# Attention scores from three 32-row products per head instead of one 96-row product

## The diff under test

The stacks and their DMAs are gone. The scores of four units (the four heads of a chunk, one 128-row tile) are made together: three terms by four heads, twelve products of 32 rows each, read straight from the split q and k, where head j lies in partitions 32j to 32j+31. The four heads write four PSUM banks. The split parts are held twice. The bank of the weighted v is given up: its products take a turn in the two projection banks. VectorE takes four units one after the other at every fourth slot, the ring of probabilities grows from 6 to 10 tiles, and the tables of slots are set anew, with 22 copies of transposed tiles on VectorE and 42 on ScalarE instead of 28 and 36.

```diff
-RING = 6
+RING = 10
+S_BANKS = 4
+SCORE_AT = -3
...
-COPIES_BY_VECTOR = (1, 2, 4)
-LAST_COPIES_BY_VECTOR = (1, 3, 5, 8, 9, 10, 11, 13, 14, 15)
+COPIES_BY_VECTOR = ((2, 3, 4), (0, 1, 3, 5), (0,), (0, 1, 4, 5), (0, 1), (0, 1), (1, 4))
+LAST_COPIES_BY_VECTOR = (1, 2, 8, 9, 10, 13)
...
-        s_ps = ps("s_ps", [P, AHEAD + 1, N])
+        s_ps = ps("s_ps", [P, S_BANKS, N])
         t_ps = ps("t_ps", [P, 2, N])
-        o_ps = ps("o_ps", [P, N])
         proj_ps = ps("proj_ps", [P, 2, N])
...
-            def make_scores(g):
-                s, c, nt, j = unit(g)
+            def make_scores(group):
+
+                g = group * PER
+                s, c, nt, _ = unit(g)
                 n = s * CHUNKS + c
                 if nt == 0:
 
-                    pe.wait_ge(stack_in[j], (n + 1) * STACK_DMAS * 16)
-                if g > AHEAD:
-
-                    pe.wait_ge(neg_a, g - AHEAD)
-                stack = qk_stack[n % 2]
-                nc.tensor.matmul(s_ps[:, g % (AHEAD + 1), :], stack[:, 0, j, nt * P:(nt + 1) * P], stack[:, 1, j, :],
-                                 start=True, stop=True).then_inc(scores, 1)
+                    pe.wait_ge(q_lo_done, n + 1)
+                    pe.wait_ge(k_lo_done, n + 1)
+                if group:
+
+                    pe.wait_ge(neg_a, g)
+                terms = (("q_hi", "k_hi"), ("q_hi", "k_lo"), ("q_lo", "k_hi"))
+                for i, (q, k) in enumerate(terms):
+                    for j in range(PER):
+                        head = slice(j * HD, (j + 1) * HD)
+                        mm = nc.tensor.matmul(s_ps[:, (g + j) % S_BANKS, :], part_of(n, q)[head, nt * P:(nt + 1) * P],
+                                              part_of(n, k)[head, :], start=(i == 0), stop=(i == len(terms) - 1))
+                mm.then_inc(scores, 1)
...
-                if 0 <= slot + AHEAD < SLOTS:
-                    make_scores(slot + AHEAD)
+                if slot == FIRST_SLOT:
+                    make_scores(0)
+                elif (slot - SCORE_AT) % PER == 0 and PER <= slot - SCORE_AT < SLOTS:
+                    make_scores((slot - SCORE_AT) // PER)
...
-                if slot < SLOTS:
-                    add_adj_and_max(slot)
+                if slot % PER == 0 and slot < SLOTS:
+                    for g in range(slot, slot + PER):
+                        add_adj_and_max(g)
```

More of the change, by code:

```diff
@@ L31 @@
 COPY_LAG = 4
-RING = 6
+RING = 10
+S_BANKS = 4
+SCORE_AT = -3
 FIRST_SLOT = -AHEAD - 1
-BLOCK_LAGS = (4, 3, 4, 4, 3, 2, 1, 1)
-COPIES_BY_VECTOR = (1, 2, 4)
-LAST_COPIES_BY_VECTOR = (1, 3, 5, 8, 9, 10, 11, 13, 14, 15)
-QK_PLAN = {(0, 1): ((-1, (2, 2, 2, 5, 1), 4, 4), (3, (4, 8), 5, 7)),
[6 rows of a table removed]
-V_PLAN = {(0, 1): (-3, (8,), 0),
[6 rows of a table removed]
-O_PLAN = {(0, 0): (82, (2, 0, 2, 1, 0, 7), 88),
[3 rows of a table removed]
[L63 to L80, removed]
@@ L82 @@
-KEEP_AT = 11
+BLOCK_LAGS = (5, 5, 5, 4, 3, 3, 2, 1)
+COPIES_BY_VECTOR = ((2, 3, 4), (0, 1, 3, 5), (0,), (0, 1, 4, 5), (0, 1), (0, 1), (1, 4))
+LAST_COPIES_BY_VECTOR = (1, 2, 8, 9, 10, 13)
+QK_PLAN = {(0, 1): ((-2, (6, 3, 0, 0, 3), 3, 4), (4, (10, 2), 6, 6)),
[6 rows of a table added]
+V_PLAN = {(0, 1): (-3, (6, 2), 0),
+          (0, 2): (5, (1, 9, 2), 8),
+          (0, 3): (7, (8, 0, 4), 10),
+          (1, 0): (22, (7, 1, 4), 25),
+          (1, 1): (25, (6, 2, 1, 0, 0, 0, 3), 32),
+          (1, 2): (35, (8, 4), 37),
+          (1, 3): (47, (2, 2, 3, 5), 51)}
@@ new lines @@
+O_PLAN = {(0, 0): (76, (6, 1, 2, 0, 3), 81),
+          (0, 1): (81, (11, 0, 0, 1), 85),
+          (0, 2): (86, (3, 1, 8), 89),
+          (0, 3): (89, (8, 0, 0, 0, 1, 1, 0, 2), 97)}
+LAST_O_PLAN = {0: (120, 120, 126, 132),
+               1: (121, 121, 124, 132),
+               2: (128, 129, 129, 137),
+               3: (128, 130, 135, 138),
+               4: (124, 131, 139, 140)}
+NORM_PLAN = ((10, 13), (10, 14), (12, 14), (12, 17))
+HT_PLAN = ((16, 16, 17), (18, 18, 21), (18, 18, 21), (19, 22, 23))
@@ L84 @@
+WEIGH_BLOCKS_AT, WEIGH_AT, WEIGH_LAST_AT = 14, 6, 7
+WEIGH_LAST_BLOCKS_AT = 10
+FINISH_AT = {'invert': 1, 'spread': 6, 'copy': 9, 'normalise': 10, 'round': 11}
+FINISH_LAST_AT = {'invert': 1, 'spread': 5, 'copy': 6, 'normalise': 7, 'round': 8, 'split': 10}
+FINISH_LAST_BLOCKS_AT = {'invert': 1, 'spread': 4, 'copy': 6, 'normalise': 10, 'round': 11, 'split': 13}
+ROUND_WO_AT = (55, 68, 72, 76)
+KEEP_AT = 14
 WARM_UP = 11
@@ L88 @@
 V_ORDER = ((0, 0), (0, 1), (1, 0), (1, 1), (0, 2), (0, 3), (1, 2), (1, 3), (2, 0), (2, 1), (2, 2), (2, 3))
-FIRST_BY_ACT = (3,)
 def graph_attention(nc, x, adj, wq, wk, wv, wo, out):
@@ L106, in graph_attention @@
     HALF_SCALE = 0.5 * float(D) ** -0.5
-    STACK_DMAS = 3
     BLOCK = 32
@@ L128, in graph_attention @@
         wo_stage = sb("wo_stage", [P, WO_STAGES, D])
-        qk_stack = [sb(f"qk_stack{i}", [3 * HD, 2, PER, N], F32R) for i in range(2)]
-        qk_parts = sb("qk_parts", [P, 4, N], F32R)
-        q_lo, q_hi, k_hi, k_lo = (qk_parts[:, i, :] for i in range(4))
+        qk_parts = sb("qk_parts", [P, 2, 4, N], F32R)
         q_raw = sb("q_raw", [P, N])
@@ L180, in graph_attention @@
         resid_in = [sem(f"resid_in{nt}") for nt in range(NT)]
-        stack_in = [sem(f"stack_in{j}") for j in range(PER)]
         w_first_hi = {k: sem(f"w{k}_first_hi") for k in "qk"}
@@ L234, in f, with part_of @@
             return ap.bitcast(F32)
+        def part_of(n, name):
+            return qk_parts[:, n % 2, ("q_lo", "q_hi", "k_hi", "k_lo").index(name), :]
         def staged(k, first, last):
@@ L299, in copied_by_act @@
         def copied_by_act(g):
-            return g % CU - HALF not in COPIES_BY_VECTOR if g // CU < last else g % CU not in LAST_COPIES_BY_VECTOR
+            return g % CU - HALF not in COPIES_BY_VECTOR[g // CU] if g // CU < last else g % CU not in LAST_COPIES_BY_VECTOR
         def last_copies(g):
@@ L334, in graph_attention @@
         planned += [(LAST_O_PLAN[nt][0], ("o", 1, nt)) for nt in range(2)]
+        planned += [(n * CU + end * PER - 1 + weigh_offset(n, first), ("w", *divmod(n, CHUNKS)))
+                    for n, first, end in weighs if first and n < last]
         products = [tile for _, tile in sorted(planned)]
@@ L342, in bank_freed @@
                 return {"q": q_copied, "k": k_copied}[kind], 4 * s + i
-            done = {"h": hT_lo_done, "v": v_copied, "o": out_done}[kind]
+            done = {"h": hT_lo_done, "v": v_copied, "o": out_done, "w": oT_done}[kind]
             return done, 4 * s + i + 1
@@ L365, in o_bank, with pv_bank @@
             _, first, end = out_tile(s, i)
-            bank = s_ps[:, late_unit(i) % (AHEAD + 1), :] if s == B - 1 and i >= 2 else proj_bank("o", s, i)
+            bank = s_ps[:, late_unit(i) % S_BANKS, :] if s == B - 1 and i >= 2 else proj_bank("o", s, i)
             return bank[:, first:end]
+        def pv_bank(n):
+            return s_ps[:, (SLOTS - len(last_out_tiles) + 1) % S_BANKS, :] if n == last else proj_bank("w", *divmod(n, CHUNKS))
         def share(slots, slot):
@@ L432, in exchange @@
                                 exchanged[r], 16)
[L434 to L447, removed]
             def load_residual(s, nt):
@@ L472, in _ @@
             load_qk("q", wq, 1, CHUNKS, w_in["q"])
+            load_adj(0, 0)
+            load_qk("k", wk, 1, CHUNKS, w_in["k"])
+            load_wo(0)
+            load_adj(0, 3)
+            load_adj(0, 1)
             sp.wait_ge(hT_made, NT)
             load_x(1, 1)
-            load_qk("k", wk, 1, CHUNKS, w_in["k"])
-            load_adj(0, 0)
-            fill_stack(0, 0)
+            load_x(1, 2)
             load_adj(0, 2)
-            load_adj(0, 1)
-            load_adj(0, 3)
             load_x(1, 3)
-            load_x(1, 2)
             load_x(1, 0)
-            fill_stack(0, 1)
             exchange(0)
-            load_wo(0)
-            fill_stack(0, 2)
+            load_wo(1)
             exchange(1)
-            fill_stack(0, 3)
             exchange(2)
             load_adj(1, 0)
-            fill_stack(1, 0)
-            load_wo(1)
+            load_adj(1, 1)
+            load_adj(1, 2)
             exchange(3)
-            load_adj(1, 1)
+            load_wo(2)
+            load_wo(3)
+            load_residual(0, 0)
             load_adj(1, 3)
-            fill_stack(1, 1)
-            load_adj(1, 2)
-            load_wo(2)
             exchange(4)
-            load_residual(0, 0)
-            load_wo(3)
-            fill_stack(1, 2)
             load_residual(0, 2)
             load_residual(0, 1)
+            load_residual(0, 3)
             exchange(5)
+            store(0, 2)
+            store(0, 3)
+            load_residual(1, 2)
             store(0, 0)
-            fill_stack(1, 3)
+            store(0, 1)
+            load_residual(1, 3)
             exchange(6)
-            store(0, 2)
-            load_residual(0, 3)
-            store(0, 3)
+            load_residual(1, 0)
             exchange(7)
```

(42 more changed lines are left out.)

## The program it belongs to

```python
h = jnp.maximum(_layernorm(x, axis=-1), 0.0)
q, k, v = split_heads(h @ Wq.T), split_heads(h @ Wk.T), split_heads(h @ Wv.T)
a = jnp.einsum('bhnd,bhmd->bhnm', q, k) * D ** (-0.5) + 2 * adj
a = jnp.where(jnp.any(a != 0, axis=-1, keepdims=True), a, -jnp.inf)
p = jax.nn.softmax(a, axis=-1)
p = jnp.where(jnp.isnan(p), 0.0, p)
o = jnp.einsum('bhnm,bhmd->bhnd', p, v)
out = x + o.transpose(0, 2, 1, 3).reshape(B, N, D) @ Wo.T
```

## Where the time went without the edit

| | before |
|---|---|
| time, median of 3 runs | 217.77 us (217.37 to 221.57) |
| the profiled execution's own time | 217.76 us |
| its span on the slowest core | 215.9 us (210.9 to 215.9 over the cores) |
| PE busy | 200.8 us (93%) |
| VectorE busy | 173.0 us (80%) |
| ScalarE busy | 147.9 us (69%) |
| GpSimd busy | 104.2 us (48%) |
| score products, 128 of them, busy | 55.7 us |
| DMA `qk_stack<-qk_parts`, issues on the SyncE queue | 93, 128 KB each, 2.5 us to landing |

### Its profile

The page is one execution under the profiler, slowest core; times in us unless marked ns, Lnnn a source line. Parts: engine busy times, 40 slices in busy tenths (PEclk is TensorE's granted clock), DMA queues, the critical chain, the costliest instruction groups (busy, mean ns, idle before and its releaser), DMA issues.

```text
span 215.9 us, 4643 instructions; the slowest of 8 cores (210.9 to 215.9 us)
## 1 busy us (share of the span) xinstructions
PE 200.8 (93%) x1464; PEld 154.6 (72%) x1464; DVE 173.0 (80%) x425; ACT 147.9 (69%) x355; POOL 104.2 (48%) x139
## 2 busy tenths in 40 slices
PE   7899679999969999999999998999999978989994
PEld 7897558878856688688768774785787656557773
DVE  3666327899897979997995789899999999999173
ACT  2346327474796699697969697999689788957120
POOL 2350231518931783089206875994595094038400
PEclk9999979999999999999999999999999999999999
DMA  5899993088885287757687996698997678229734
GB/s 147 258 171 272 246 235 133 5 192 204 197 205 129 50 196 172 172 134 160 158 183 199 232 239 164 150 221 214 243 226 182 159 177 215 75 49 207 206 107 168
DMA packets 18504, 38.06 MB, mean 176 GB/s; under 512 B 3760, under 2 KB 4016, under 8 KB 18480
## 3 DMA queue, kind: packets, MB, share of 16 engines
q1 hardware_dynamic: 18240, 37.37, 70.6%
q10 hardware_dynamic: 240, 0.39, 0.8%
HBM read 10.49 MB, written 2.10 MB: 58 GB/s over the span
## 4 chain that ended last, share of the span: by engine, by line
PE 60%; DMA 9%; SPq 9%; DVE 8%; POOL 5%; issue 4%; ACT 2%; DVEq 0%; POOLq 0%
PE proj_ps L530 13%; PE o_ps L673 12%; PE s_ps L627 10%; PE t_ps L635 8%; PE proj_ps L578 6%; SPq L446 5%; PE proj_ps L602 5%; DMA qk_stack<-qk_parts 4%; DVE ring L788 3%; SPq L431 3%; PE s_ps L544 3%; DMA rows<-in_x 3%; DVE turned L800 2%; DMA swapped<-turned 2%; POOL swapped L1097 2%
## 5 line engine op out<-in xcount | busy, mean ns | idle before, releaser
L951 ACT ACTIVATE ring<-ring,neg_max 128x512 f32<-128x512 f32 x128 | 91.9, 720 | 26.3 <-DVE neg_max L788 25.9
L788 DVE CUSTOM_DVE_ANT_0 ring<-s_ps,adj_sb 128x512 f32<-128x512 f32 x128 | 83.6, 676 | 13.4 <-PE s_ps L627 13.1
L627 PE MATMUL s_ps<-qk_stack 96*128 96x512 f32 x128 | 55.7, 454 | 4.3 <-DMA qk_stack<-qk_parts 2.8
L800 DVE STREAM_TRANSPOSE turned<-ring 128x512 f32<-128x512 f32 x64 | 41.6, 688 | 0.0
L635 PE MATMUL t_ps<-ident,ring 128*128 128x128 f32 x256 | 38.8, 274 | 1.8 <-ACT pT L957 1.6
L635 PEld LDWEIGHTS t_ps<-ident,ring 128*128 128x128 f32 x256 | 30.8, 141 | 11.1 <-issue 2.8
L1097 POOL COPY swapped<-turned 32x1024 f32<-32x1024 f32 x32 | 33.5, 1047 | 3.3 <-POOL wq_lo L1072 0.5
L627 PEld LDWEIGHTS s_ps<-qk_stack 96*128 96x128 f32 x128 | 23.8, 191 | 12.5 <-DVE neg_max L788 3.8
L805 DVE COPY pT<-t_ps 128x512 f32<-128x512 f32 x28 | 19.3, 690 | 11.4 <-PE t_ps L635 10.7
L951 ACT ACTIVATION_READ_ACCUMULATOR ring<-ring,neg_max 128x1 f32 x128 | 24.6, 192 | 0.0
L957 ACT ACTIVATE pT<-t_ps 128x512 f32<-128x512 f32 x36 | 21.0, 582 | 1.1 <-PE t_ps L635 1.1
(11 more groups left out here) (110 smaller groups left out, 376.1 us busy)
## 6 DMA issues: line engine op xcount, KB each, us to landing
swapped<-turned SPq DMA_DIRECT2D x96, 128.0 KB, 2.3
qk_stack<-qk_parts SPq DMA_DIRECT2D x93, 128.0 KB, 2.5
rows<-in_x SPq DMA_DIRECT2D x8, 256.0 KB, 5.8
adj_sb<-in_adj SPq DMA_DIRECT2D x8, 256.0 KB, 4.4
v_first<-in_x SPq DMA_DIRECT2D x8, 256.0 KB, 3.2
out<-v_first SPq DMA_DIRECT2D x7, 256.0 KB, 2.3
turned<-in_wv SPq DMA_DIRECT2D x2, 512.0 KB, 5.6
wo_stage<-in_wo SPq DMA_DIRECT2D x4, 256.0 KB, 4.2
```

Of the source, the lines that this page charges most:

```text
L627: nc.tensor.matmul(s_ps[:, g % (AHEAD + 1), :], stack[:, 0, j, nt * P:(nt + 1) * P], stack[:, 1, j, :], start=True, stop=True).then_inc(sc ...
L788: nc.vector.tensor_tensor_reduce(ring[:, g % RING, :], s_ps[:, g % (AHEAD + 1), :], adj_sb[:, nt, :], -2.0, 3e38, ALU.add, ALU.min, neg_ma ...
L800: nc.vector.transpose(turned_by_unit[:, u], ring[:, g % RING, :]).then_inc(blocks_T, 1)
L951: nc.scalar.activation(ring[:, g % RING, :], ring[:, g % RING, :], ACT.Exp, bias=neg_max[:, g % UNITS:g % UNITS + 1], scale=-1.0, accum_ou ...
```

## Timing with the edit

Slower: a run takes 2.6% more time than it did.

The kernel after takes 223.70 us (median of 4 runs, 222.83 to 224.35), before took 219.07 us over the runs it shared with it. The ratio is 1.0256 with a 95% interval of 1.0203 to 1.0308: slower by 2.6%.

The account below looks back on a forecast made before the run. TensorE was taken to bound the kernel from about 28 us on, with VectorE fuller only near 190 us. Sum: 217.8 - 2.9 (score groups) - 2.8 (first stack's wait), late stretch zero, = 212.1 us; range 205 to 220 us.

Parts of the forecast that it names:

- TensorE bounds the middle, so the change is worth what it takes from its stream: From about 28 us on: TensorE busy without a gap in the middle, only near 190 us is VectorE fuller.
- A group of twelve costs 0.83 us instead of the 0.92 us of four, 2.9 us saved: Scores: row groups side by side, estimate between 0.69 and 0.92 us a group; 32 groups save 2.9 us.
- The wait for the first stack goes: 2.8 us: Start of the kernel: TensorE idles 2.76 us for the first stack, and that wait goes, saving 2.8 us.
- Fewer DMAs and copies help late, units in fours take as much: zero: Late stretch, VectorE 96% busy: relief from DMAs and six copies offset by units in fours and v's shared banks; zero.
- The rival, row groups in turn, 277 us: Scores: row groups don't overlap, a group costs 1.84 us more, 59 us over 32 groups; slower in general given 0.13.

Follow-up runs that it names:

- by threes: Kernel before without stacks, four copies of the split parts, units bunched by threes in three score banks, ring of 10 tiles: 225.90 us, ratio 1.0219.

## Review

### Why the prediction was wrong

I forecast 212.1 us, 2.6% faster, and measured was 223.7 us, 2.6% slower (1.020 to 1.031) and outside my range of 205 to 220. The main cause: four units are made together so that four row groups can be used, and the schedule in fours that this takes (four banks filled and emptied at once, v's products in the projection banks, tables and loads dealt around that) cost 4.7 us, where I had put nothing. With four 96-row products in the kernel after, so that the shape of before was back but the fours stayed, it took 220.9 us; without the stacks but with units one by one, in the banks and slots of before and with four copies of the split q and k, 216.2 us (both leave the low-part terms out). The second cause: the 32-row products, forecast to save 2.9 us, added 2.8 us (220.9 to 223.7 us). Taking the stacks away had brought 1.6 us from the 217.8 us of before, 1 to 2% by the runs of before beside it. These steps add up, 217.8 - 1.6 + 4.7 + 2.8 = 223.7 us; as before itself lay between 217.8 and 219.5 us, each is good to about 1 us. That bunching alone can cost this much was measured too: the kernel without stacks took 216.2 us one by one and 225.9 us by threes, and TensorE's waits for VectorE to empty the banks rose from 0.9 to 9.1 us on one core.

Point by point:

- **TensorE bounds the middle, so the change is worth what it takes from its stream.** Held as a way of counting. From the first score to the last block turn (VectorE's 64th transpose, behind which the last exchange by DMA starts) TensorE's stream, the distances from one product's start to the next without idle time, grew from 157.1 to 163.6 us and its idle time from 6.3 to 9.1 us, which is the 9.5 us that this part grew; from that turn to the end it was 23.6 us before and 23.7 us after.
- **A group of twelve costs 0.83 us instead of the 0.92 us of four, 2.9 us saved.** The 0.92 us was right, the 0.83 us too low, and the group was counted alone, without its borders. The row groups do run side by side: twelve products hand over after 0.90 us. Twelve times the 0.23 us of one is 2.76 us, so this is 3.07 times as fast as in turn. The Trainium skill's page TensorE: Matmul & The Clock Gate, section Measured speedup vs the span model, has 3.07 times for four 32-row products, and the trace agrees. At 28 of the 32 places, compared at full clock with the run that has four 96-row products there, the group is 0.08 us shorter in itself (0.90 us against 0.98), but the distances ahead of it are 0.10 us longer (0.26 against 0.16) and that of the product behind it 0.08 us longer (0.27 against 0.19): 1.44 us against 1.32. Over 32 groups this is 3.6 us more, and the time grew by 2.8 us, where I had it fall by 2.9 us. Behind a projection a group started after 0.32 us, mostly, where a 96-row product did after 0.23, and behind transposes after 0.20 us instead of 0.03. The Trainium skill's page TensorEngine Tiling (Array Packing), section Key Properties, says that a change of tiling mode drains TensorE; the trace fits that with those later starts, though no row shows the draining itself.
  Over the whole way the stream at full clock rose by 3.9 us, from 156.9 us (before, six cores) to 160.8 us (after with four copies of the split parts, three cores). Of this, 1.9 us is eight more projections that come before the last block turn. Counted by kind, scores have 8.5 us less of it (37.1 to 28.6 us) and transposes 7.5 us more, but that is no price of either: a score product that starts 0.03 us behind a transpose has 0.31 us to the next product, and behind a projection 0.23 us, so part of what before's scores seem to take belongs to the transposes ahead of them.
- **The wait for the first stack goes: 2.8 us.** The wait was real but on one core: 2.76 us on core 4, which I had read, and 0 to 0.77 us on the seven others. The first score did come 3.0 us sooner (26.5 to 23.4 us), because the new order puts it ahead of 13 of v's products: with the stacks out and the old order it came at 26.2 us. And TensorE was full there, so the gain was gone at the start of chunk 1 (the 17th unit, 52.6 us in both). What removing the stacks is worth, 1.6 us instead of 2.8, came later, mostly in chunk 4, where GpSimd had waited for a stack DMA ahead of its splits (10.9 us on core 4): with them out, and four copies, chunk 5 (the 81st unit) began at 137.2 us instead of 139.4 us.
- **Fewer DMAs and copies help late, units in fours take as much: zero.** This term had no number behind it, and it failed by 4.7 us; with the group's 5.7 us (2.9 saved against 2.8 added) and the 1.2 us of the stacks it makes the 11.6 us between forecast and measurement. From 180 to 200 us TensorE was idle 3.9 us instead of 2.1 us, and VectorE, at 90%, was not full. The loss isn't only late: against the kernel without stacks and one by one, the one with four 96-row products in fours was 1.3 us ahead at the start of chunk 4 (115.9 us against 117.2), 2.7 us behind at that of chunk 5, and 5.5 us behind at the last block turn (193.2 us against 187.7).
- **The clock** was not in the forecast. At 1.2 GHz (0.5 of full) for stretches of 3.4 us, two or three on seven of the eight cores between 169 and 194 us, where in the profile of before three cores had one such stretch each, none after 138 us. Windows of after around two of them, 2 us each (busy us and count of PE, PEld, DVE, ACT, POOL, then granted clock, DMA share, GB/s):

```profile
170.00:172.00 2.00, 0.72 (x13) 0.49 (x12) 2.00 (x8) 2.00 (x5) 1.92 (x3) 1.00 0.80 163
172.00:174.00 2.00, 2.00 (x20) 1.04 (x16) 2.00 (x4) 2.00 (x7) 0.28 (x1) 0.58 0.99 370
...
180.00:182.00 2.00, 0.18 (x5) 0.21 (x8) 2.00 (x7) 2.00 (x6) 1.75 (x2) 1.00 0.96 217
182.00:184.00 2.00, 2.00 (x18) 1.54 (x18) 1.24 (x4) 1.06 (x5) 1.89 (x3) 0.64 0.90 203
```

  Ahead of each TensorE was busy 0.72 and 0.18 of 2 us, waiting for VectorE to empty four banks; in the same part of before the windows from 176 and 180 us have it busy 1.25 and 1.14 us, and the clock stayed at 1.00. With four copies of the parts in the kernel after, cores without such stretches were 0.3 to 1.8 us faster over the last 77 us than cores with two or three, so the clock can be only a part of the 4.7 us. That the longer waits bring the clock down fits these rows and isn't shown. Other rows speak against it as the whole account: in the kernel after with four copies, core 0's TensorE stood still for 2 us and its clock stayed at 1.00 to the end of the kernel:

```profile
175.00:177.00 2.00, 0.00 (x0) 0.00 (x0) 2.00 (x8) 1.84 (x4) 1.14 (x1) 1.00 0.57 131
```

  With four 128-row products the idle time was longer (10.4 us) and the low part shorter (3.2 us), and by threes it was 12.6 us with the clock at 1.00 on four cores throughout.
- **The rival, row groups in turn, 277 us,** did not come about: a group would have taken 2.76 us.

A further cause was tested and ruled out for the kernel after. Stacks had also been buffers: once copied, the split parts were free. With two copies of the parts and no stacks GpSimd waits 29 us in all for scores, and in the kernel before with only the stacks taken out this made 232.5 us. In the kernel after, four copies in place of two changed the time by 0.3 us (223.4 against 223.7 us, from two runs), so its tables hide these waits.

Open is how the 4.7 us divide between bunching itself, v's products in the projection banks, the new tables and order of loads, and the clock. With four 128-row products, units one by one took 231.2 us with the tables of after, against 221.9 us in fours, so tables and bunching belong together; the tables of before with shared banks weren't run. A kernel with 32-row products and tables searched anew wasn't tried.

### What to carry to other kernels

Price a packed matmul by what stands at its borders: the sum of the start-to-start distances ahead of it, in it and behind it, at the same place with and without packing, and not by products times columns. One distance alone misleads, as a product can start early and hold the next to its time. Ask what packing forces on the engines around it: here four outputs at once meant four banks released at once, and the schedule around that cost more (4.7 us) than the transfers it saved (1.6 us). A staging copy is also a buffer; before taking it away, find out who may now overwrite its source only later, and which in-order engine waits there. A wait that is read from the slowest core is checked on the others before it is counted as a saving.

### What the runs showed of the hardware

- Row groups overlap: twelve 32-row products of 512 columns took 0.90 us to the next product, 3.07 times as fast as in turn at 0.23 us. Four products of 128 rows in a group took 0.99 us at the same place.
- A group's first product started 0.32 us behind a projection, mostly, where a 96-row or 128-row product started after 0.23 us, and the product behind the group had 0.34 us to the next instead of 0.23. A 96-row product among 128-row projections had 0.23 us ahead of it and behind it, as one among its own shape.
- A transpose had 0.11 us to another transpose, 0.20 us to a 32-row group, and 0.03 us to a 96-row or 128-row product; but that product then had 0.31 to 0.32 us to the next, not 0.23, so that both together took what they take apart (0.34 us).
- In the kernel after the granted clock fell to half for 3.4 us at a time late in the kernel; on the slowest core TensorE had been busy 0.72 and 0.18 of 2 us ahead. With four copies of the parts it was busy 0.00 of 2 us on a core whose clock stayed at 1.00.
